# A graph network on one core: the offsets' table ahead of the last gates, three plane buffers, pairs in six rounds and sums in two, chunk bounds loaded one tile early

## What was changed

The offsets' table is computed in the last layer round before that round's gate products. The corner table's planes go through three buffers in place of two, with the store loop written out. Pairs stand 32 to a dense round and 68 in the first layer round. Sums are spread over the second and third layer rounds, 52 each, and since they hold PSUM banks 4 to 7, the gate products come in two lots (20 and 5 of 25). In the adjacency the first and last tile of a chunk are loaded into registers before the last tile of the chunk ahead, which stands outside the loop.

```diff
-    ZS = 2 * ZT
+    ZBUFS = 3
...
-    upto = [min(min(i, COUNTS) * 24 // 25 + max(i - COUNTS, 0) * 54 // 25, NPAIR) for i in ...]
+    upto = [min(min(i, COUNTS) * 32 // 25 + max(i - COUNTS, 0) * 69 // 25, NPAIR) for i in ...]
-    SUMS = [range(j * 2 * GTURNS // NJ, (j + 1) * 2 * GTURNS // NJ) for j in range(NJ)]
+    SPAN = LAYERS - 1
+    SUMS = [range(j * 2 * GTURNS // (SPAN * NJ), (j + 1) * 2 * GTURNS // (SPAN * NJ)) for j in range(SPAN * NJ)]
+    SUM0 = (ROUNDS + LAYERS - SPAN) * NJ
+    FIRST = 20
...
SP, stores of the corner table
-            with sp.Fori(0, NJ) as j:
-                for c1 in range(CELLS):
-                    sp.wait_ge(z_act, CELLS * j + c1 + 2)
-                    for p0, p1 in ((0, 112), (112, NP)):
-                        sp.dma_start(zt[bass.ds(j, 1), c1, p0:p1].squeeze(0),
-                                     zs[p0:p1, c1 % 2, 0:ZT]).then_inc(z_stored[c1 % 2], 16)
+            for m in range(CELLS * NJ):
+                sp.wait_ge(z_act, m + 2)
+                for p0, p1 in ((0, 112), (112, NP)):
+                    sp.dma_start(zt[m // CELLS, m % CELLS, p0:p1],
+                                 zs[p0:p1, m % ZBUFS]).then_inc(z_stored[m % ZBUFS], 16)
...
PE, adjacency (DVE's chunk_onehots in the same way)
-            def chunk_sums(r, e, k0, copied):
+            def chunk_sums(r, e, k0, copied, tiles, following):
-                g0, g1 = nc.values_load_multi_w_load_instructions(first_of[...], engines=(PE,), ...)[1]
+                first, last = tiles
...
-                with pe.Fori(g0, g1) as g:
+                with pe.Fori(first, last) as g:
+                    tile_sums(g)
+                ahead = chunk_tiles(*following) if following else None
+                tile_sums(last)
                 pe.matmul(PS[0:1, b0 + BANK - 1:b0 + BANK], zeros_l[:, 0:1], iota16[:, 0:1], start=True,
                           stop=True).then_inc(a_sum, 1)
+                return ahead
...
PE, layer_round
+                if l == LAYERS - 1:
+                    pe.wait_ge(sum_copied, 2 * (ROUNDS + l + 1))
+                    transposes(h64, H)
+                    products(sT[0:H], w3[:, :], H, 8)
+                    transposes(h64, H)
+                    products(sT[0:H], w4[:, :], 3, 25)
...
                 for j in range(NJ):
-                    c = BANK * (j // 5) + 3 * D * (j % 5)
+                    if j == FIRST:
+                        mm.then_inc(mm_done, 1)
+                        n_mm[0] += 1
+                        pe.wait_ge(mm_ready, n_mm[0])
+                    c = BANK * (j % FIRST // 5) + 3 * D * (j % 5)
...
ACT, after its part of a layer round
+                    if k >= LAYERS - SPAN:
+                        first = k - (LAYERS - SPAN)
+                        load_messages(first * GTURNS // SPAN, (first + 1) * GTURNS // SPAN)
...
DVE, layer_round, after the copies of the sums
                 cp.then_inc(sum_copied, 1)
+                if l == LAYERS - 1:
+                    offsets_table()
                 signal(mm_ready)
...
DVE, after the last layer
             layernorm(4)
-            offsets_table()
```

More of the change, by code:

```diff
@@ L86, in gnn_kernel @@
     SHARE = N * 3 // 16 * 4
-    upto = [min(min(i, COUNTS) * 24 // 25 + max(i - COUNTS, 0) * 54 // 25, NPAIR) for i in range((ROUNDS + LAYERS) * NJ + 1)]
+    upto = [min(min(i, COUNTS) * 32 // 25 + max(i - COUNTS, 0) * 69 // 25, NPAIR) for i in range((ROUNDS + LAYERS) * NJ + 1)]
     LACE = [range(a, b) for a, b in zip(upto, upto[1:])]
-    assert upto[-1 - NJ] == NPAIR and E < 2 ** 16
-    SUMS = [range(j * 2 * GTURNS // NJ, (j + 1) * 2 * GTURNS // NJ) for j in range(NJ)]
+    SPAN = LAYERS - 1
+    assert upto[-1 - SPAN * NJ] == NPAIR and E < 2 ** 16
+    SUMS = [range(j * 2 * GTURNS // (SPAN * NJ), (j + 1) * 2 * GTURNS // (SPAN * NJ)) for j in range(SPAN * NJ)]
+    SUM0 = (ROUNDS + LAYERS - SPAN) * NJ
+    FIRST = 20
     SPREAD = [min(50 + n * 4 // 3, NG - 1) for n in range(G2 // GT)]
@@ L175, in gnn_kernel @@
         trow = basis_all[:, 0:G * 4].rearrange("p (g c) -> p g c", c=4)
-        hotT = arena[0:NP, ZS + ZT:ZS + ZT + 2 * BANK].rearrange("p (b n) -> p b n", b=2)
-        assert ZT + 2 * BANK <= ZS and 2 * ZS <= U * 8 * H + 2 * N
+        hotT = arena[0:NP, ZBUFS * ZT:ZBUFS * ZT + 2 * BANK].rearrange("p (b n) -> p b n", b=2)
+        assert ZBUFS * ZT + 2 * BANK <= U * 8 * H + 2 * N
         xprod = arena[:, 0:2 * 8 * H].rearrange("p (h u c f) -> p h u c f", h=2, u=2, c=4)
@@ L205, in gnn_kernel @@
         hatq = arena[:, HQ0:HQ0 + 2 * B * NP].rearrange("p (b u q) -> p b u q", b=2, u=B)
-        zs = arena[:, 0:2 * ZS].rearrange("p (h c) -> p h c", h=2)
+        zs = arena[:, 0:ZBUFS * ZT].rearrange("p (h c) -> p h c", h=ZBUFS)
         oneq = arena[:, 0:2 * B * NP].rearrange("p (b u q) -> p b u q", b=2, u=B)
@@ L356, in gnn_kernel @@
         z_dve, z_act = sem("z_dve"), sem("z_act")
-        z_stored = [sem(f"z_stored{h}") for h in range(2)]
+        z_stored = [sem(f"z_stored{h}") for h in range(ZBUFS)]
         t_stored = sem("t_stored")
@@ L373, in gnn_kernel @@
         STAGES = [("hats", 0), ("adj", 0)] + [("dense", k) for k in range(ROUNDS)]
-        STAGES += [("layer", k) for k in range(LAYERS)] + [("sums", 0), ("offsets", 1), ("grouped", 1)]
+        STAGES += [("layer", k) for k in range(LAYERS)] + [("offsets", 1), ("grouped", 1)]
         GATHERS = [s for s in STAGES if s[0] == "grouped"]
@@ L385, in gnn_kernel, with corners @@
             n_raw += 2 * turns_of[s]
-        def corners(plane, c1, d1):
-            to = zs[0:NP, c1 % 2, 0:ZT].rearrange("p (b q f) -> p b q f", q=SIDES, f=D)
+        def corners(plane, m, d1):
+            to = zs[0:NP, m % ZBUFS].rearrange("p (b q f) -> p b q f", q=SIDES, f=D)
             c0 = (plane % 2) * ZBANKS * BANK
@@ L401, in _ @@
             for h in range(2):
-                sp.sem_inc(z_stored[h], 32)
                 sp.sem_inc(a_stored[h], 64)
@@ L621, in gathers @@
             def gathers(stage):
-                for h in range(2):
-                    pool.wait_ge(z_stored[h], 32 + 32 * 2 * NJ)
+                for h in range(ZBUFS):
+                    pool.wait_ge(z_stored[h], 32 * len(range(h, CELLS * NJ, ZBUFS)))
                 pool.wait_ge(edges_ready, 4)
@@ L718, in products, with chunk_tiles @@
                 mm.then_inc(mm_done, 1)
-            def chunk_sums(r, e, k0, copied):
+            def chunk_tiles(r, c):
+                return nc.values_load_multi_w_load_instructions(
+                    first_of[0:1, bass.ds(2 * CH * r + 2 * c, 2)], engines=(mybir.EngineType.PE,),
+                    min_val=0, max_val=G - 1)[1]
+            def chunk_sums(r, e, k0, copied, tiles, following):
                 c, h = e % CH, e % 2
                 b0 = 4 * BANK * h
-                g0, g1 = nc.values_load_multi_w_load_instructions(
-                    first_of[0:1, bass.ds(2 * CH * r + 2 * c, 2)], engines=(mybir.EngineType.PE,),
-                    min_val=0, max_val=G)[1]
+                first, last = tiles
                 pe.wait_ge(a_copied, copied)
@@ L734, in chunk_sums, with tile_sums @@
                               diag[:, bass.ds(CW * c + n * HW + NJ - 1 - r, HW)], start=True, stop=True)
-                with pe.Fori(g0, g1) as g:
+                def tile_sums(g):
                     pe.wait_ge(ahot_ready, g + k0 + 1)
@@ L754, in adjacency @@
                 with pe.Fori(0, NJ // 2) as i:
+                    tiles = chunk_tiles(2 * i, 0)
                     for e in range(2 * CH):
-                        chunk_sums(2 * i + e // CH, e, 8 * i + 4 * (e // CH) + e % CH, 2 * CH * i + e + 1)
+                        following = (2 * i + (e + 1) // CH, (e + 1) % CH) if e + 1 < 2 * CH else None
+                        tiles = chunk_sums(2 * i + e // CH, e, 8 * i + 4 * (e // CH) + e % CH, 2 * CH * i + e + 1,
+                                           tiles, following)
+                tiles = chunk_tiles(NJ - 1, 0)
                 for c in range(CH):
-                    chunk_sums(NJ - 1, c, 4 * (NJ - 1) + c, NG - CH + c + 1)
+                    tiles = chunk_sums(NJ - 1, c, 4 * (NJ - 1) + c, NG - CH + c + 1, tiles,
+                                       (NJ - 1, c + 1) if c + 1 < CH else None)
             def turn_rows(b):
@@ L806, in blocks @@
                         knot_products(b)
-                    if k == ROUNDS + LAYERS - 1:
-                        for q in SUMS[j]:
+                    if i >= SUM0:
+                        for q in SUMS[i - SUM0]:
                             message_sums(q)
@@ L819, in layer_round @@
                 pe.wait_ge(sum_copied, 2 * (ROUNDS + l + 1))
[L821 to L825, removed]
-                for j in range(NJ):
-                    c = BANK * (j // 5) + 3 * D * (j % 5)
+                pe.wait_ge(x_copied, min(LACE[(ROUNDS + l + 1) * NJ - 1].stop + 1, NPAIR))
+                for j in range(NJ):
+                    if j == FIRST:
```

(61 more changed lines are left out.)

## The program it belongs to

```
1  out = segment_sum(h[src] * norm, dst)
2  four times: x = relu(a1 * segment_sum(x[src], dst) + bias)
3  three layers: gates of  segment_sum(nw * (x @ W)[src], dst) + b;   C = I*T;   out = O * tanh(C)
4  h = elu(spline_conv(1, pseudo, stn1));  h = elu(spline_conv(h, pseudo, stn2))
   t = elu(h @ stn3 + b3) @ stn4 + b4                      # offsets, 3 numbers per node
   new_pseudo = clip(pseudo + t[col] - t[row], 0, 1)
   spline_conv(x, new_pseudo, conv)                        # z[col, 8 corners] weighted, summed over row
```

## Baseline

| what | before |
|---|---|
| time, median of 3 runs | 4600.3 us (4598.77 to 4606.58) |
| profiled execution, its time / its span | 4616.06 / 4614.3 us |
| busy PE / DVE / POOL / ACT | 2903.8 / 2891.6 / 2649.7 / 864.1 us |
| adjacency: first and last tile product (L741) on PE | 1146.0 and 2085.4 us |
| dense rounds: their transposes (L838) start | 2205.52, 2300.94, 2390.32, 2480.68, 2570.33 us |
| layer rounds: their gate products (L828) start | 2782.48, 3000.40, 3292.23 us |
| message sums (L879) with a block's product (L800), third layer, in the chain | 6.91 us x32, 3.13 us x12 |
| gathers of the offsets (L616) | x416, 964 ns each and 0.30 us between two |
| stores of the corner table (last in the chain of waits) | 3953.89 us + 8.61 us |

### Profiler output for the unedited kernel

One profiled execution on the slowest core, in us unless ns is written; L12 is line 12 of the kernel. 1 busy time (PEld: TensorE's weight loads), 2 busy tenths in 40 slices (PEclk: granted clock), 3 DMA queues, 4 the chain that ended last, 5 costly groups with the idle time before them and its releaser, 6 DMA issues.

```text
span 4614.3 us, 68099 instructions
## 1 busy us (share of the span) xinstructions
PE 2903.8 (63%) x16201; PEld 2067.8 (45%) x16202; DVE 2891.6 (63%) x6087; ACT 864.1 (19%) x1415; POOL 2649.7 (57%) x2557
## 2 busy tenths in 40 slices
PE   2444178365888888886889666679637777433333
PEld 2223068355666666662434333356535555332332
DVE  7999977765766666665677555532424444566666
ACT  0000000000111111116788322200103333100000
POOL 1377777877713477763555454500057776277776
PEclk9556555676999999998899787766558787555555
DMA  4000003000222333369889997978127777433333
GB/s 167 2 4 4 3 3 48 2 2 9 64 71 75 97 115 112 112 108 221 221 216 230 229 237 184 240 179 210 30 49 252 234 249 239 131 93 89 89 93 83
DMA packets 242082, 553.45 MB, mean 120 GB/s; under 512 B 100176, under 2 KB 145619, under 8 KB 217853
## 3 DMA queue, kind: packets, MB, share of 16 engines
q1 hardware_dynamic: 112016, 419.65, 31.7%
q0 software_dynamic: 87696, 89.40, 9.7%
q10 hardware_dynamic: 42192, 42.22, 4.1%
HBM read 313.77 MB, written 237.25 MB: 119 GB/s over the span
## 4 chain that ended last, share of the span: by engine, by line
PE 14%; POOL 14%; DMA 12%; issue 6%; DVE 5%; ACT 2%; ACTq 1%; SPq 0%; DVEq 0%; POOLq 0%
POOL arena L631 10%; DMA arena<-rows_h 5%; PE PS L800 3%; PE PS L879 3%; POOL basis L616 3%; DMA tab_z<-arena 3%; PE PS L936 2%; DMA hT<-adj 2%; PE PS L779 1%; DVE arena L1747 1%; ACT arena L1008 1%; ACT arena L1050 1%; DMA wide<-adj 1%; PE PS L828 1%; ACTq L1015 1%
## 5 line engine op out<-in xcount | busy, mean ns | idle before, releaser
L592 POOL DMA_INDIRECT msgs<-arena,crow x456 | 460.7, 1010 | 464.4 <-DVE arena L1491 371.0
L741 PE MATMUL PS<-arena 128*125 x4032 | 655.0, 307 | 65.7 <-issue 26.7
L616 POOL DMA_INDIRECT basis<-tab_t,row x416 | 401.2, 964 | 498.1 <-DMA tab_t<-t 371.6
L604 POOL DMA_INDIRECT arena<-tab_h,cdst x456 | 434.3, 952 | 356.8 <-DVEq L1150 154.4
L741 PEld LDWEIGHTS PS<-arena 128*125 x4032 | 512.2, 137 | 199.1 <-issue 193.0
L631 POOL DMA_INDIRECT arena<-tab_z,row x416 | 467.8, 1125 | 222.7 <-issue 126.4
L570 POOL DMA_INDIRECT rows_dram<-acc,early x392 | 441.3, 1126 | 200.3 <-issue 123.4
L579 POOL DMA_INDIRECT rows_cell<-wide,early x392 | 423.3, 1080 | 123.5 <-issue 123.5
L895 PE MATMUL PS<-wb 128*125 128x32 f32 x832 | 195.7, 398 | 409.5 <-DVEq L1700 409.5
L1448 DVE TENSOR_SCALAR arena<-iota_k,pay,basis 128x126 f16 x1512 | 394.6, 336 | 0.2 <-issue 0.2
L1443 DVE TENSOR_SCALAR arena<-iota,dstg 128x626 f16 x504 | 205.3, 407 | 296.1 <-PE PS L741 168.8
(11 more groups left out here) (275 smaller groups left out, 5141.5 us busy)
## 6 DMA issues: line engine op xcount, KB each, us to landing
tab_z<-arena SPq DMA_DIRECT2D x100, 1120.0 KB
arena<-adjw SPq DMA_DIRECT2D x37, 1367.2 KB
hT<-adj SPq DMA_DIRECT2D x56, 683.6 KB
wide<-adj SPq DMA_DIRECT2D x54, 683.6 KB
adjw<-acc SPq DMA_DIRECT2D x125, 273.4 KB
wide<-adjw SPq DMA_DIRECT2D x19, 1367.2 KB
hT<-adjw SPq DMA_DIRECT2D x19, 1367.2 KB
adj<-acc SPq DMA_DIRECT2D x125, 136.7 KB
```

The source lines that it names most:

```text
L592: nc.gpsimd.indirect_dma_start(out=msgs, out_offset=bass.IndirectOffsetOnAxis(ap=crow[:, 2 * b + u:2 * b + u + 1], axis=0), in_=xmsg[:, b ...
L604: nc.gpsimd.indirect_dma_start(out=hrow[:, n % GS, t, :], out_offset=None, in_=tab_h, in_offset=bass.IndirectOffsetOnAxis(ap=cdst[:, g:g + ...
L616: nc.gpsimd.indirect_dma_start(out=trow[:, g, :], out_offset=None, in_=tab_t, in_offset=bass.IndirectOffsetOnAxis(ap=row2[:, g:g + 1], axi ...
L741: mm = pe.matmul(PS[0:NP, at:at + HW], asrc[:, bass.ds(slot * (4 * LW) + l * LW, NP)], ahot[:, bass.ds(slot * (2 * HW) + n * HW, HW)], sta ...
```

## Measured

Faster: a run takes 1.6% less time than it did.

The changed kernel takes 4521.0 us (median of 4 runs, 4518.3 to 4534.8) against 4599.5 us of the kernel before beside it: a ratio of 0.9844, with a 95% interval of 0.9824 to 0.9863. That is 78.5 us less by the medians and 72 by the ratio. The two profiled spans, 4614.3 and 4516.5 us, differ by 97.8 us; the profiled execution of before, 4616.06 us, is longer than each of the timed ones.

The account below looks back on a forecast made before the run. It took PE, later POOL, to bound the adjacency, the stream of counts the dense rounds, and gathers the build. Terms summed to -98 us, about 4505; allowing the dense rounds a little more gave 4510 us, between 4455 and 4570.

Parts of the forecast that it names:

- six terms: Adjacency -30, dense rounds +30, first layer +9, last layers -60, gates in two lots +3, build -50: sum -98 us.
- the corner table's build: Corner table's build: gathers start 34 us sooner and three buffers cut waits for stores, together -50 us.
- the first layer: First layer round: takes 14 more pairs, costing +9 us.
- The last two layers: Second and third layers: the third falls from 292 to about 225 us, the second keeps its time, -60 us.
- the gates in two lots: Gate products: splitting them into two lots costs +3 us.
- the dense rounds: Five dense rounds: the stream of counts sets them; eight more pairs each cost +6 us a round, +30 in five.
- The adjacency's -30: Adjacency: the earlier load hides half a wait, 0.5 us in the first 50 chunks, plus a few of slack: -30 us.
- 34 us to this move: Build: the table ahead of gates and layernorm starts POOL's 416 gathers 34 us sooner; waits fall by about that.
- 15 to the third plane buffer: Build: three buffers attack 153.6 us of store waits, but gathers become the limit again, so -15 us.
- -18 us for these terms: Dense rounds +30, first layer +9, last layers -60, gates in two lots +3.
- The way to a slower kernel that the prediction named: Dense rounds each grow 20 us with PE and scatters full, loads only move their stall: about 4620 us; slower 0.07.

## Afterwards

### Why the prediction was right, and where a term of it was not

The kernel was forecast at 4510 us, 4455 to 4570, and takes 4521.0 us. The forecast was a sum of six terms, -98 us (which gives 4502 us from 4600, and not "about 4505"). Two were near: the corner table's build, -50 predicted and -45.1 in the traces, and the first layer, +9 and +4.4. The last two layers fell by 70.1 us in place of 60, and the gates in two lots cost nothing in place of 3. The largest cost, the dense rounds, was 18 us short. The adjacency's -30 came out as -27.1 by a mechanism that was wrong in good part, which is luck.

The main cause of the gain is that POOL begins its 416 gathers of the offsets sooner, while the corner table is being built. They take about 1.27 us each, some 527 us in all, and the build does not end before them. With the table moved ahead alone the kernel took 4564.4 us in place of 4593.3, a ratio of 0.9929. The prediction gave 34 us to this move and 15 to the third plane buffer, which alone brought 12 us (0.9975): it removed 85 us of waiting for stores, and 68 us of it returned as waiting for the gathers. Together the stretch from the third layer's gates (after the change, the table's transposes) to the corner gathers fell by 45.1 us. The traces divide it: the first gather comes 48.2 us behind the start of this stretch in place of 84.5, the gathers take 529 us in place of 527, and the corner gathers follow the last of them by 86.5 us in place of 97.2. The Trainium skill, "Perfetto Trace Analysis", section "What 'DMA-bound' means", tells apart a bound on specific DMA engines and one on the sequencer that issues, whose track is then solid with DMA slices. By the trace this case is the second kind: POOL issued one gather after the other, 0.30 us apart, while the DMA share from 3330 to 3830 us was 0.76.

The chunk bounds were the second gain: alone 4568.9 us, a ratio of 0.995. The prediction had -30, from half of a 0.97 us wait that would be hidden in the first 50 chunks only, as later chunks follow POOL. (The 0.97 us is a mean that holds one wait of 14.4 us; the other 120 are 0.86 us each.) The traces show that nothing of the load is hidden: PE's gap of 0.85 us at the chunk's start, with 0.29 us at its loop, became one of 1.25 us ahead of the last tile, and over the adjacency PE idles 171 us before and 174 after. What fell is PE's busy time, from 768.4 to 721.0 us, as the small products between two chunks now follow each other without a gap. The last of 125 chunks came 45 us sooner, 0.36 us each. The gain went on late in the adjacency too: from 1700 to 1900 us PE started 4% more products, though POOL issued as fast as before. Part of it was lost at the end instead. With this part alone, the last tile was done 43 us sooner and the dense rounds began 25 us sooner: from 2046 to 2067 us PE and DVE stood idle, while the last stores and gathered rows had still to land and the DMA engines had a share of 0.98 at 58 GB/s. Why these transfers are slow stays open.

The term that was mis-sized is the dense rounds, "+6 us a round, +30 in five", because the stream of counts was taken to set them. They grew by 48.0 us in five, 9.6 a round. Before the change the stream did stand in the chain of waits, with 58 of 365 us in four rounds; after it PE's and ACT's own work has taken that place. With nearly half of the counts' bytes left out of the changed kernel, the DMA share there fell from 0.85 to 0.46 and a round stayed at 99.4 us; only the first dense round became shorter, 98.1 us in place of 108.3. PE and ACT were busy in 27.00 of 27 us inside such a round already before the change. PE's busy share of 0.83 over 200 us, from which the prediction took room for more work, was a mean over full blocks and the turn between two rounds, where PE waits. Each of the eight more pairs then costs most of its work: PE spends 1.48 us on one (142.0 us of products and turns for 96 pairs in three rounds), and the round grew by 1.2 us for each.

Dense rounds and layers together are close to an exchange. The third layer fell by 65.0 us, the second by 5.1, and the first grew by 4.4. Pairs and sums redistributed alone, with the gates in two lots, gave 4586.1 us, a ratio of 0.9986 with an interval of 0.996 to 1.0013, where the sum had -18 us for these terms. So the redistribution, the largest piece of moved work, brought little or nothing of the 78.5 us.

The +3 us for gates in two lots did not appear: from the first layer's gate products to the addition of their bias it takes 13.9 us in place of 15.5.

The way to a slower kernel that the prediction named had PE full in the dense rounds and the load's stall only moved, with an end near 4620 us. Both came true, but a round grew by 9.6 us and not by 20, and the chunks became shorter even so.

In the traces the stretches ahead of the final gathers add up to -89.9 us, against -98 in the sum: the 18 us missed at the dense rounds were met in part by 10 more at the last layers. The four parts timed alone add up to 72 us, and the whole change is 72 to 79 us faster. That the forecast lies within 11 us of the measured time is helped by misses of opposite sign.

### What to carry to other kernels

Read whether an engine has room from a stretch inside the loop, not from a mean that holds the turns between loops: here an engine at 83% of a long window was full where the work would go. Where several engines and the DMA are full in the same stretch, take work off one of them and see whether the stretch becomes shorter. When a chain of small gathers feeds a stage, start the chain earlier before adding buffers to the stage: here a third buffer mostly turned one wait into the other. A register load that was moved ahead of other work of the same engine still stopped that engine; look for where the gap reappears, and compare busy time as well as idle time.

### What was not expected of the hardware

The gap behind PE's register load does not shrink with its place: 0.85 us between chunks and 0.29 us at the loop, 1.25 us ahead of a chunk's last tile. In the dense rounds after the first, DMA engines at a mean share of 0.85 and 215 GB/s were no limit in the changed kernel: at 0.46 and 129 GB/s, with the granted clock at a mean of 0.91 in both, the same 200 us held 1139 products in place of 1136. At the end of the adjacency, in the kernel with the chunk bounds alone, the DMA engines were full at about a quarter of that rate: a share of 0.98 for 58 GB/s over 21 us. And the final gathers, with the same work in every kernel here, took between 593.9 and 613.6 us in seven traces, a spread as large as what two of the four parts brought together; single traces are better compared stretch by stretch than by their ends.
